# Attention A of a four-layer kernel: products that lag over the border of heads, maxima 1.5 heads ahead, scores on all 128 rows where they run alone

## The diff under test

The three last products of a head are issued among the first tiles of the next head's scores. The loop before the steps issues the maxima of one and a half heads instead of two, so that step s holds the second half of the maxima of head s + 1 and the first half of those of head s + 2. The accumulator's copy, the turn of its result, the split of the maxima, the copy of the values and the normalising stand at other places of a step, and the loads follow the new order. Scores with no scores of the other kind beside them (`scores1` ahead of the loop, `scores2` after the last maxima) use all 128 rows, of which the other half holds zeros in at least one operand; the clearing of the operands covers all rows.

```diff
--- before.py
+++ after.py
@@ -39,8 +39,7 @@
 SIDE2, HALF_ROWS = 64, 64
 LAG = 3
 RING1, RING2 = 3, 3
-TURN_OUT_AT, TURN_MAX_AT = 2, 6
-NORMALISE_AT = 14
+COPY_OUT_AT, TURN_OUT_AT, SPLIT_AT, TURN_MAX_AT = 3, 3, 6, 7
 
 CLIP = 1.0 - 1e-7
 POWER = -3.2
@@ -297,6 +296,7 @@
             units1 = [(i, c, min(c + BANK, (i + 1) * P)) for i in range(NT) for c in range(0, (i + 1) * P, BANK)]
             units2 = [(i, max(i * P, c), c + BANK) for i in range(NT) for c in range(0, T, BANK) if c + BANK > i * P]
             n1, n2 = len(units1), len(units2)
+            ahead1 = n1 + n1 // 2
             first_unit = {i: n for n, (i, _, _) in reversed(list(enumerate(units2)))}
             last_unit = {i: n for n, (i, _, _) in enumerate(units2)}
             pt_bufs = 4
@@ -373,39 +373,34 @@
 
                         for g in range(2):
                             load(g, q2[g], k2[g], SIDE2, in2[g])
+
+                        sp.wait_ge(ready1, n1)
+                        load(2, q1[0], k1[0], 0, in1[0])
                         load_max(0, 0)
-                        for g in range(2):
-
-                            sp.wait_ge(ready1, n1 * (g + 1))
-                            load(g + 2, q1[g], k1[g], 0, in1[g])
 
                         def step(s, par, half):
+                            if has_head(s, 3):
+
+                                sp.wait_ge(ready1, n1 * (s + 2))
+                                load(s + 3, q1[1 - par], k1[1 - par], 0, in1[1 - par])
                             if has_head(s, 1):
                                 load_max(s + 1, 1 - par)
-                            if has_head(s, 4):
-
-                                sp.wait_ge(ready1, n1 * (s + 3))
-                                load(s + 4, q1[par], k1[par], 0, in1[par])
                             if has_head(s, 2):
 
                                 sp.wait_ge(ready2, n2 * (s + 1))
                                 load(s + 2, q2[par], k2[par], SIDE2, in2[par])
 
-                        for k in range(0, H // 2 - 2):
-                            step(k * 2, 0, k)
-                            step(k * 2 + 1, 1, k)
-                        for s in range(H - 4, H):
-                            step(s, s % 2, s // 2)
+                        all_steps(sp, step)
 
                     @block.vector
                     def _(dve):
                         link = Linked(dve, clear_steps)
                         for stack in q1 + k1:
-                            nc.vector.memset(stack[0:HALF_ROWS, :].bitcast(mybir.dt.uint32), 0)
+                            nc.vector.memset(stack[:].bitcast(mybir.dt.uint32), 0)
                         for stack in q2:
-                            nc.vector.memset(stack[SIDE2:SIDE2 + HALF_ROWS, :].bitcast(mybir.dt.uint32), 0)
+                            nc.vector.memset(stack[:].bitcast(mybir.dt.uint32), 0)
                         for stack in k2:
-                            nc.vector.memset(stack[SIDE2:SIDE2 + HALF_ROWS, :], 1.0)
+                            nc.vector.memset(stack[:], 1.0)
                         nc.vector.memset(upper[:], 0.0)
                         for v in vst:
                             link(nc.vector.memset(v[:], 0.0))
@@ -428,7 +423,7 @@
                                                     rsum[:].unsqueeze(3).broadcast_to([P, CH, CH, HD]),
                                                     ALU.mult).then_inc(normalised, 1)
 
-                        def maxima(head, before=None):
+                        def maxima(head):
                             for n, (i, c0, c1) in enumerate(units1):
 
                                 dve.wait_ge(ready1, head * n1 + (n + 1))
@@ -439,8 +434,6 @@
                                 else:
                                     step = nc.vector.tensor_reduce(most, scores, AX, ALU.max)
                                 step.then_inc(taken1, 1)
-                                if n == NORMALISE_AT and before is not None:
-                                    normalise(before)
 
                             dve.wait_ge(taken1, head * n1 + n1)
                             steps = Linked(dve, max_steps, head * max_links)
@@ -450,17 +443,11 @@
                             dve.wait_ge(split, head * split_links)
                             steps(nc.vector.tensor_scalar(negmax[:], pmax[:, 0, :], -1.0, None, ALU.mult))
 
-                        maxima(0)
-                        maxima(1)
-
-                        def step(s, par, half):
-                            before = None if at_first(s) else s - 1
-                            if has_head(s, 2):
-                                maxima(s + 2, before)
-                            else:
-                                normalise(before)
-
-                        all_steps(dve, step)
+                        for head in range(H):
+                            maxima(head)
+                            if head >= 2:
+                                normalise(head - 2)
+                        normalise(H - 2)
                         normalise(H - 1)
 
                     @block.gpsimd
@@ -496,20 +483,18 @@
 
                         copy_values(0, 0)
                         split_max(0)
-                        split_max(1)
 
                         def step(s, par, half):
-                            if has_head(s, 1):
-                                if not at_first(s):
-
-                                    pool.wait_ge(pv_done, s * NT)
-
-                                    nc.gpsimd.tensor_tensor(word[:], zeros[:, 0:1], zeros[:, 0:1], ALU.add)
-                                copy_values(s + 1, 1 - par)
                             for i in range(NT):
                                 mask_diagonal(s, i)
-                            if has_head(s, 2):
-                                split_max(s + 2)
+                                if i == LAG + 1 and has_head(s, 1):
+
+                                    pool.wait_ge(pv_done, s * NT)
+
+                                    nc.gpsimd.tensor_tensor(word[:], zeros[:, 0:1], zeros[:, 0:1], ALU.add)
+                                    copy_values(s + 1, 1 - par)
+                                if i == SPLIT_AT and has_head(s, 1):
+                                    split_max(s + 1)
 
                         all_steps(pool, step)
 
@@ -533,9 +518,9 @@
 
                         def step(s, par, half):
                             for n, (i, c0, c1) in enumerate(units2):
-                                if i == 1 and units2[n - 1][0] == 0 and not at_first(s):
+                                if n == first_unit[COPY_OUT_AT] and not at_first(s):
                                     copy_acc(s - 1)
-                                if i == TURN_MAX_AT + 1 and units2[n - 1][0] == TURN_MAX_AT and has_head(s, 1):
+                                if n == first_unit[TURN_MAX_AT + 1] and has_head(s, 1):
                                     copy_max_row(s + 1)
 
                                 act.wait_ge(ready2, s * n2 + (n + 1))
@@ -554,22 +539,24 @@
 
                         pe.wait_ge(consts, 1)
 
-                        def scores1(head, par, n):
+                        def scores1(number, rows):
+                            head, n = divmod(number, n1)
                             i, c0, c1 = units1[n]
-                            number = head * n1 + n
+                            if n == 0:
+
+                                pe.wait_ge(in1[head % 2], head // 2 * 32 + 32)
                             if number >= RING1:
 
                                 pe.wait_ge(taken1, number - RING1 + 1)
-                            nc.tensor.matmul(ps1[number % RING1][:, 0:c1 - c0], q1[par][0:HALF_ROWS, i * P:(i + 1) * P], k1[par][0:HALF_ROWS, c0:c1],
+                            nc.tensor.matmul(ps1[number % RING1][:, 0:c1 - c0], q1[head % 2][rows, i * P:(i + 1) * P], k1[head % 2][rows, c0:c1],
                                              start=True, stop=True).then_inc(ready1, 1)
 
-                        def scores2(head, par, n):
+                        def scores2(head, par, n, rows):
                             i, c0, c1 = units2[n]
                             number = head * n2 + n
                             if number >= RING2:
 
                                 pe.wait_ge(exped, number - RING2 + 1)
-                            rows = slice(SIDE2, SIDE2 + HALF_ROWS)
                             nc.tensor.matmul(ps2[number % RING2][:, c0 - (c1 - BANK):], k2[par][rows, i * P:(i + 1) * P], q2[par][rows, c0:c1],
                                              start=True, stop=True).then_inc(ready2, 1)
 
@@ -601,33 +588,32 @@
                             pe.wait_ge(split, head * split_links + split_links)
                             nc.tensor.transpose(psM, mparts[:], identb[:]).then_inc(m_turned, 1)
 
-                        for g in range(2):
-
-                            pe.wait_ge(in1[g], 32)
-                            for n in range(n1):
```

(39 more changed lines are left out.)

## What the kernel has to compute

```python
# B, T, C, H = 2, 2048, 256, 16 (attention A); every layer: x = x + layer(layernorm(x))
q3 = (x @ wq).reshape(b, t, h, 3).transpose(0, 2, 1, 3)
k3 = (x @ wk).reshape(b, t, h, 3).transpose(0, 2, 1, 3)
v = (x @ wv).reshape(b, t, h, hd).transpose(0, 2, 1, 3)          # hd = 16
q_on_dir = einsum('bhtd,hd->bht', q3, head_dirs)
k_on_dir = einsum('bhtd,hd->bht', k3, head_dirs)
scores = einsum('bhtd,bhsd->bhts', q3, k3) * scale + q_on_dir[..., :, None] * k_on_dir[..., None, :]
attn = softmax(where(causal, scores, -inf))
out = einsum('bhts,bhsd->bhtd', attn, v).transpose(0, 2, 1, 3).reshape(b, t, c) @ wo
# then a mixture-of-experts layer, attention B, and the mixture-of-experts layer again
```

## The kernel as it stood

| quantity | value |
|---|---|
| time, median of 3 runs | 3053.57 us (3031.39 to 3102.31) |
| profiled execution | 3039.31 us; span of its slowest core 3037.6 us |
| spans of the 8 cores | 3015.2 to 3037.6 us |
| busy over the span | PE 73%, DVE 83%, ACT 78%, POOL 30% |
| mean granted TensorE clock, cores 0 to 3 / 4 to 7 | 0.851 / 0.861 |
| attention A in the span | about 103 to 595 us |

### Its profile

One profiled execution on the slowest core, in us unless ns is written; L12 is line 12 of the kernel. 1 busy time (PEld: TensorE's weight loads), 2 busy tenths in 40 slices (PEclk: granted clock), 3 DMA queues, 4 the chain that ended last, 5 costly groups with the idle time before them and its releaser, 6 DMA issues. The chain is left out here.

```text
span 3037.6 us, 29733 instructions; the slowest of 8 cores (3015.2 to 3037.6 us)
## 1 busy us (share of the span) xinstructions
PE 2216.8 (73%) x10468; PEld 792.5 (26%) x10468; DVE 2534.5 (83%) x3509; ACT 2367.1 (78%) x2101; POOL 911.3 (30%) x524
## 2 busy tenths in 40 slices
PE   5599999989545786676866767667676686676856
PEld 3122222254221222222222222222222222222213
DVE  3788887066558999999999999999999999999943
ACT  1077776500127899999999999999999999999991
POOL 0022222100010153362542624426244262452600
PEclk8589987699765898898988989889888898888987
DMA  2100000100120000000000000000000000000001
GB/s 66 27 12 17 17 18 12 32 0 1 36 63 21 11 1 11 11 1 11 2 9 11 1 11 9 2 11 1 11 11 1 11 1 11 11 1 1 1 0 40
DMA packets 28115, 39.69 MB, mean 13 GB/s; under 512 B 5824, under 2 KB 22976, under 8 KB 27968
## 3 DMA queue, kind: packets, MB, share of 16 engines
q1 hardware_dynamic: 27968, 37.79, 4.8%
HBM read 27.62 MB, written 9.96 MB: 12 GB/s over the span
## 5 line engine op out<-in xcount | busy, mean ns | idle before, releaser
L1427 POOL TENSOR_TENSOR ab_f<-ab_f 128x3072 f32<-128x3072 f32 (+2 forms) x150 | 794.7, 5307 | 1183.0 <-DVE ab_neg L1351 1183.0
L1280 PE MATMUL ab_psX<-ab_f,ab_per_right 128*128 128x512 f32 x768 | 433.6, 647 | 301.3 <-ACT ab_f L1457 301.1
L1345 DVE TENSOR_SCALAR ab_f<-ab_psC 128x1024 f32<-128x1024 f32 (+1 forms) x614 | 597.6, 1033 | 49.4 <-PE ab_psC L1251 26.3
L1361 DVE TENSOR_TENSOR ab_f<-ab_psC,ab_f 128x1024 f32<-128x1024 f32 (+1 forms) x615 | 590.7, 1033 | 5.5 <-PE ab_psC L1255 3.7
L1251 PE MATMUL ab_psC<-ab_qs,ab_ks 97*128 97x512 bf16 (+1 forms) x1024 | 393.1, 422 | 168.0 <-DVE ab_f L1345 93.9
L1466 ACT ACTIVATE ab_f<-ab_f 128x2048 f32<-128x2048 f32 x256 | 492.0, 1922 | 1.0
L1251 PE MATMUL ab_psC<-X 97*128 97x512 bf16 (+1 forms) x1024 | 380.2, 407 | 118.9 <-DVE ab_f L1345 85.0
L1443 ACT ACTIVATE ab_f<-ab_f 128x4096 f32<-128x4096 f32 x128 | 454.8, 3608 | 3.2 <-POOL ab_f L1427 2.3
L1475 ACT ACTIVATE ab_f<-ab_f 128x4096 f32<-128x4096 f32 x128 | 450.9, 3603 | 1.8 <-DVE ab_f L1361 1.6
L1255 PE MATMUL ab_psC<-ab_neg,ab_two 128*128 128x512 fp8e4 x1024 | 410.0, 400 | 0.0
L546 ACT ACTIVATE aa_pt<-aa_ps 128x512 f32<-128x512 f32 (+3 forms) x640 | 302.6, 546 | 126.3 <-PE aa_ps L573 124.3
(11 more groups left out here) (183 smaller groups left out, 2001.1 us busy)
## 6 DMA issues: line engine op xcount, KB each, us to landing
f_ew<-in_expert_w SPq DMA_DIRECT2D x4, 1024.0 KB
aa_q<-parts_a_q SPq DMA_DIRECT2D x32, 96.0 KB
aa_k<-parts_a_k SPq DMA_DIRECT2D x32, 96.0 KB
parts_b_q<-pb_part SPq DMA_DIRECT2D x24, 128.0 KB
parts_b_k<-pb_part SPq DMA_DIRECT2D x24, 128.0 KB
X<-in_x SPq DMA_DIRECT2D x4, 512.0 KB, 7.7
parts_a_q<-pa_part SPq DMA_DIRECT2D x24, 64.0 KB, 1.9
parts_a_k<-pa_part SPq DMA_DIRECT2D x24, 64.0 KB, 1.9
```

What stands on the lines that cost most here:

```text
L1280: nc.tensor.matmul(psX[k % 2][:], per_right[:], f[:, i, c:c + BANK], start=True, stop=False)
L1345: last = nc.vector.tensor_scalar(place_of(n)[:, a:b, :], cosine, CLIP, -CLIP, ALU.min, ALU.max)
L1361: last = nc.vector.tensor_tensor(place_of(n)[:, a:b, :], numerator, place_of(n)[:, a:b, :], ALU.mult)
L1427: nc.gpsimd.tensor_tensor(cols, cols, cols, ALU.mult).then_inc(squared, 1)
```

## On the chip

The edit saved 0.66% of the run time.

The changed kernel takes 3029.1 us (median of 21 runs, 3003.13 to 3079.97) against 3034.22 us for the kernel before in the same sets of runs (median of 21). In some executions of either kernel one half of the chip (cores 0 to 3 or 4 to 7) shows a lower clock and takes over 1% longer; without them the ratio is 0.9934, 95% interval 0.9905 to 0.9964: about 20 us faster (0.0066 x 3034). The forecast was 43 us.

What follows compares the result with a forecast made beforehand. Attention A, about 490 of 3053.57 us, was bound by VectorE in the opening and TensorE's low clock in the tail. Savings of 15 (fewer heads alone), 20 (mixed heads) and 8 us (tail) made 43: 3010 us, range 2978 to 3046.

Steps and rivals of the forecast that it cites:

- The opening: Start of attention A, row maxima alone, carried by VectorE: shortened from two heads (48.50 us) to 1.5 heads (36.4 us).
- The tail: End of attention A, exponentials alone: 26 us a head instead of 31.6, 8 us saved; even chance the clock holds.
- faster mixed heads: Attention A's heads mixing exponentials and maxima: 25.6 us a head instead of 27.0, 20 us saved.
- ScalarE's wait of 1.3 to 1.5 us at the border: Between heads, behind three bundled products: 1.48 or 1.33 us, said to cost ScalarE nothing once the products are spread.
- The forecast of a slower kernel: Accumulator's copy and mid-head split hold TensorE 4 us a head: 64 us over 16 heads, 3075 us; slower given 0.04.

## Looking back

### Why the prediction was right about the ends and wrong about the mixed heads

**Main cause of the measured outcome.** Attention A got 19 us shorter (476.7 to 457.6 us, medians of the cores), about the 0.66% that were gained. It comes from the two ends. The opening, in which only maxima run, fell from 47.4 to 31.8 us. The tail, in which only exponentials run, fell from 60.6 us for two heads (clock 0.72) to 35.9 us for one and a half (clock 1.00). The 14.5 mixed heads between took 20.7 us back: 13.2 us for half a head more, some 6.5 us for stretches at a granted clock of 0.81 that six of the eight cores had in this one execution, and about 1 us because a mixed head did not get faster (26.4 us on the two other cores, 26.3 before). The forecast had put 20 us of its 43 us on faster mixed heads; without that term its sum is 23 us, and about 20 were measured.

**The opening.** The forecast was 36.4 us from 48.5; it became 31.8 from 47.4 by the measure used here. The forecast scaled the length with the number of heads and so left out that the first head's maxima are now turned and loaded while the rest of the opening runs. With the change but the old lead of two heads the opening took 42.4 us, 5 us less; the 128 rows by themselves left it at 47.3 us.

**The tail.** It was given 39 us, a price between a tail at the old clock and one at full clock, with an even chance that the clock would hold; it took 35.9 us at a clock of 1.00. (Cores 2 and 3, at 0.81, took about 40 us.) That this price came so near is in part luck, as nothing had shown what the rows do. Two parts of the change do the same work here. With nothing but the 128 rows put into the kernel before, its tail fell from 60.6 to 48.4 us and its clock rose from 0.72 to 0.93. With the rows taken out of the changed kernel its tail was still only 39.8 us at 0.87. Priced one by one, these effects would be counted twice.

**The mixed heads: the step that failed.** They were to fall from 27.0 to 25.6 us, 20 us in all, since ScalarE's wait of 1.3 to 1.5 us at the border would go and the clock would rise. They did not fall: 26.3 us before, 26.9 us after as medians of the cores, 26.4 us on the two cores without stretches at 0.81. (The 27.0 us of the forecast were those of the slowest core, which stood at 0.81 from 433 to 477 and from 484 to 535 us; that alone made 0.7 us of a gain that six of the other cores did not have to give.)

Two effects of nearly equal size stand against each other:

- The clock did rise. Before, a core such as core 5 was at 1.00 in one head of three (25.35 us) and at 0.87 and 0.93 in the others (26.93 and 26.23 us); over all cores 26 of 104 mixed heads were at 1.00, after the change 58 of 104. What does it is the lag: with the products back at the end of their own step (and the accumulator's copy and turn back at tiles 1 and 2) the mixed stretch took 405.1 us at a clock of 0.89 instead of 389.5 at 0.94. The Trainium skill says on its page "TensorE: Matmul & The Clock Gate", section "A second HAM failure mode: psum-queue depth-cycling", that pauses of TensorE between groups of matmuls, as it cycles through PSUM banks, make its clock swing between its two levels and cost throughput. The rows here show the swing and its cost: same matmuls per head (x202), 25.35 us at 1.00 and 26.93 at 0.87. That the pauses cause it is not shown by them.
- At the same clock of 1.00 a mixed head became slower, 26.27 us against 25.35. The wait at the border had not been empty. VectorE ended the maxima of a head in it, with three combinations and a negation, while it had to wait anyway: TensorE issues the next head's first scores for maxima only behind the bundled products. In the kernel before, core 3, PE and DVE at one border (the combinations begin 0.2 us before the products end, and those scores start at 284.97 us):

```profile
283.87 1.10 PE L291 MATMUL aa_acc<-aa_pt,aa_vst 128*32 128x128 f32 x20
284.97 0.50 PE L563 MATMUL aa_ps<-aa_k,aa_q 64*128 64x128 bf16 x3
```

```profile
284.77 0.57 DVE L448 TENSOR_TENSOR aa_pmax<-aa_pmax 128x12 f32<-128x12 f32 x3
285.37 0.18 DVE L451 TENSOR_SCALAR aa_negmax<-aa_pmax 128x16 f32<-128x16 f32 x1
```

In the changed kernel, core 2, the same steps stand in mid-head with the normalising behind them, and from 289.80 to 291.24 us VectorE frees no bank of scores, while TensorE, which issues the two kinds of scores in turn, waits for one (last row):

```profile
289.80 0.57 DVE L441 TENSOR_TENSOR aa_pmax<-aa_pmax 128x12 f32<-128x12 f32 x3
290.40 0.17 DVE L444 TENSOR_SCALAR aa_negmax<-aa_pmax 128x16 f32<-128x16 f32 x1
290.61 0.26 DVE L419 RECIPROCAL aa_rsum<-aa_psT 128x16 f32<-128x16 f32 x1
290.90 0.43 DVE L422 TENSOR_TENSOR VO<-aa_psT,aa_rsum 128x256 f32<-128x256 f32 x1
291.24 0.29 DVE L432 CUSTOM_DVE_ANT_0 aa_ps<-aa_ps,aa_upper 128x128 f32<-128x128 f32 x1
```

```profile
291.64 0.09 PEld L551 LDWEIGHTS aa_ps<-aa_k,aa_q 64*128 64x128 bf16 x1 [0.47 <-DVE aa_pmax L432]
```

The waits of TensorE's weight loads for VectorE grew with it: 17.1 + 6.1 us before, 40.9 + 24.5 us after, over the mixed stretch of the slowest core (151.5 to 530 us and 135.3 to 527 us; us in total, times, longest). First before, then after:

```profile
PEld aa_ps L563 <- DVE aa_pmax L440: 17.1, 45, 0.8
...
PEld aa_ps L563 <- DVE aa_pmax L437: 6.1, 16, 0.5
```

```profile
PEld aa_ps L551 <- DVE aa_pmax L435: 40.9, 94, 0.5
...
PEld aa_ps L551 <- DVE aa_pmax L432: 24.5, 68, 0.6
```

Leaving out the three combinations (0.57 us) shows it: in the changed kernel a head at full clock fell from 26.27 to 25.66 us, in the kernel before it stayed at 25.30 against 25.35, with 0.5 us a head of new idle time on VectorE in their place. The difference between the two kernels thus fell from 0.92 to 0.36 us: 0.56 us are shown to be these steps. The other 0.36 us are not isolated. The normalising, which stands in the same place, was moved two maxima later together with the turn of the result, and a head still took 26.21 us; the negation was not cut on its own.

Four runs put the two moves side by side. A head at full clock took 25.35 us with the products bundled at the border and the maxima ending there (the kernel before), 26.39 us with the maxima moved to mid-head and the products left bundled, 26.4 us with the products spread and the maxima left at the border, and 26.27 us with both moved. Either move alone loses the whole microsecond, and with the maxima in mid-head the lag saves only 0.12 us at full clock: this, and not 1.3 to 1.5 us, is what the wait at the border was worth there. (Between these runs the places of the accumulator's copy and of the normalising differ too.)

Over 14.5 heads the slower pace costs 14.5 x 0.92 = 13 us. The better clock gives back about 12 us on the two cores without stretches at 0.81, where the mean head stood 1.0 us above the pace at full clock before and 0.14 us after; on the median core, 0.6 us above it after, it gave back 6 us.

**Two explanations that fell.** That the border's wait had moved to the fourth tile, where the first product and the turn of the result now stand back to back: with the turn two tiles later that wait fell from 1.47 to 0.88 us, and a head still took 26.21 us. That the lead of 1.5 heads itself is to blame: with the lead of two heads and the lag kept, a head at full clock took 26.4 us. The shorter lead costs its microsecond only where the products are bundled.

**The forecast of a slower kernel** (TensorE held up 4 us a head by the accumulator's copy and the split of the maxima) did not come about: in the heads at full clock ScalarE's longest wait is 1.47 us, before tile 4, where it was 1.14 us.

### What to carry to other kernels

A wait on one engine at a border may be the place where another engine does serial work for free; before a wait is removed, look at what the other engines do during it, and count that work as new time on the path. Price the pieces of a change at one clock: cut the trace by heads or tiles and compare pieces whose granted clock is 1.00, since a mean over mixed clocks hid here that the order of work had become 0.9 us slower while the clock became better. Take the pace from a median core, not from the slowest, and look in every trace for cores that stand at a lower clock for a time: they made most of an apparent loss of 7.5 us here.

### What the runs showed of the hardware

- Scores with zeros in the unused half of the rows raised TensorE's clock: with 128 rows instead of 64 and nothing else changed, the tail of the kernel before went from a clock of 0.72 to 0.93 and from 60.6 to 48.4 us with the same number of matmuls. In the opening, where TensorE waits for VectorE, the same rows left the clock at 0.54 to 0.65 (0.50 before) and the time as it was.
- The pace of a head at a clock of 1.00 repeats to 0.1 us over heads and cores (26.21 to 26.27 us in the changed kernel, 25.30 to 25.36 before), far more closely than the whole kernel's time does. It is not so in every order: with the lead of two heads and the lag such heads took 26.1 to 26.5 us.
- The granted clock took the values 0.50, 0.81 and 1.00 and no others, and in attention A the stretches at 0.81 came by pairs of cores: cores 2 and 3 of the kernel before (154 and 151 us of mixed stretch and tail), all but cores 0 and 1 of the changed kernel (56 to 87 us), and in the kernels without the three combinations of the maxima cores 6 and 7 (changed kernel) and cores 0 and 1 (kernel before).
